# Moving two gate floors and one weight conversion in a fused attention and mixture-of-experts kernel

### What is the reference?

```python
mod = (_silu(L0_c) @ L0_wmod).reshape(L0_c.shape[0], 6, 1, -1)
sa, ca, ga, sb, cb, gb = (mod[:, 0], mod[:, 1], mod[:, 2], mod[:, 3], mod[:, 4], mod[:, 5])
ga = (2 * (ga >= 0) - 1) * jnp.maximum(jnp.abs(ga), 0.25)
gb = (2 * (gb >= 0) - 1) * jnp.maximum(jnp.abs(gb), 0.25)
h = _layernorm(x, axis=-1) * (1 + ca) + sa
x = x + ga * _L0_attn_ref(h, ...)      # layer norm, q/k/v, causal scan, projection, layer norm, FFN
h = _layernorm(x, axis=-1) * (1 + cb) + sb
x = x + gb * _L0_ffn_ref(h, ...)       # softmax gate, best two of 8 experts, relu MLP 256-1024-256
```

### What does the change do?

The floor of gate A was done before iteration 0, that of gate B at the end of iteration 0. Both now run in iteration 1, the one iteration with F and A and without G: gate A with the "plus one" of a scale row after the values are copied out, gate B after the statistics of the next group. ScalarE's conversion of expert 1's up weights is taken out of the loop and put ahead of the head of the loop's first rows; the conversion of a later expert is written at the end of the loop's body instead of its start, with the same waits.

```diff
--- before.py
+++ after.py
@@ -1076,15 +1076,19 @@
             relus_ahead(second_u)
             rows_head(third_u)
             relus_ahead(third_u)
+
+            def next_up_hi(e):
+
+                act.wait_ge(s["up_loaded"], e * 16 + 16)
+                act.activation(other(up_hi_both, e), raw_up[:], ACT.Copy).then_inc(s["up_hi_ready"], 1)
+
+            act.wait_ge(s["up_loaded"], 16)
+            act.activation(up_hi[1][:], raw_up[:], ACT.Copy).then_inc(s["up_hi_ready"], 1)
             rows_head(U0)
 
             act.wait_ge(s["table_ready"], 1)
             with experts(act) as e:
                 pairs, odd, units = expert(act, e)
-
-
-                act.wait_ge(s["up_loaded"], e * 16 + 16)
-                act.activation(other(up_hi_both, e), raw_up[:], ACT.Copy).then_inc(s["up_hi_ready"], 1)
 
                 act.wait_ge(s["relu_done"], units * MH)
                 act.activation(b1_cur[:], b1_all[:, bass.ds(e, 1), :].rearrange("p e m -> p (e m)"), ACT.Copy) \
@@ -1092,6 +1096,7 @@
                 act.wait_ge(s["act_step"], e + 3)
                 alone(act)
                 tiles_of(act, pairs, odd, units, lambda u, width, i: expert_tile(u, width))
+                next_up_hi(e + 1)
 
 
         @block.vector
@@ -1271,14 +1276,16 @@
             step(V.tensor_scalar(next_slot[:, 0:1], next_slot[:, 0:1], float(OFF), None, ALU.subtract))
             settle()
             dve.wait_ge(s["wprep"], 7)
-            dve.wait_ge(s["mod_copied"], 2)
-            floor_gate(GA, gb_bc[:], "mod_ready")
-            dve.wait_ge(s["mod_ready"], 2 * B + 1)
-
-            def gates_out():
+
+            def gate_a_out():
 
                 dve.wait_ge(s["mod_copied"], 4)
                 step(V.tensor_scalar(mod[:, :, CB, :], mod[:, :, CB, :], 1.0, None, ALU.add))
+                floor_gate(GA, gb_bc[:], "mod_ready")
+                dve.wait_ge(s["mod_ready"], 2 * B + 1)
+
+            def gate_b_out():
+
                 floor_gate(GATE_B, gb_bc[:], "mod_ready")
                 dve.wait_ge(s["mod_ready"], 2 * B + 2)
                 step(V.tensor_copy(gb_bc[:, 0, :], mod[:, 0, GATE_B, :]))
@@ -1461,6 +1468,8 @@
                 if A:
                     elu_max(i)
                     values_out(i)
+                if F and A and not G:
+                    gate_a_out()
                 if G:
                     centre_x2(i - 2, WHOLE)
                 if F:
@@ -1506,6 +1515,8 @@
                 if NEXT:
                     h_of(i + 1)
                     stats_h(i + 1)
+                if F and A and not G:
+                    gate_b_out()
                 if G:
                     slots_of(i - 2)
                     gate_weights(i - 2)
@@ -1522,8 +1533,6 @@
                         .then_inc(s["down_ready"], 1)
                 if A:
                     rest(xt2_hi, xt2_lo, [AT[1], AT[2]], "t2_hi", "t2_lo", i)
-                if first:
-                    gates_out()
                 if F and A:
                     add_residual(i - 1, 0, xr if NEXT else xr_late)
```

### What did one profiled run look like?

The page is one execution under the profiler, slowest core; times in us unless marked ns, Lnnn a source line. Parts: engine busy times, 40 slices in busy tenths (PEclk is TensorE's granted clock), DMA queues, the critical chain, the costliest instruction groups (busy, mean ns, idle before and its releaser), DMA issues.

```text
span 796.8 us, 18378 instructions
## 1 busy us (share of the span) xinstructions
PE 753.6 (95%) x5568; PEld 691.6 (87%) x5569; DVE 595.9 (75%) x1697; ACT 431.6 (54%) x883; POOL 330.3 (41%) x318
## 2 busy tenths in 40 slices
PE   9979999999999989999799999999999999999982
PEld 6657888788887968799799998999998999999982
DVE  7998888989898978878567657766577665657663
ACT  3554647474747465645454565654646466464650
POOL 3231537373737363465415223542236223213443
PEclk9979999999999999999999999999999999999997
DMA  8600204040404050266425333442245223325342
GB/s 301 214 28 1 87 1 133 0 133 0 133 0 133 0 188 25 71 194 189 88 63 153 49 58 78 129 111 44 46 109 167 47 40 53 51 36 130 68 126 67
DMA packets 52208, 70.61 MB, mean 89 GB/s; under 512 B 6736, under 2 KB 44496, under 8 KB 52176
## 3 DMA queue, kind: packets, MB, share of 16 engines
q0 software_dynamic: 18336, 35.93, 19.7%
q1 hardware_dynamic: 33296, 33.77, 13.8%
q10 hardware_dynamic: 544, 0.52, 0.2%
HBM read 44.91 MB, written 26.34 MB: 89 GB/s over the span
## 4 chain that ended last, share of the span: by engine, by line
PE 54%; DVE 18%; issue 10%; POOL 7%; DMA 4%; ACT 2%; DVEq 2%; ACTq 0%; SPq 0%; POOLq 0%
PE ff L461 5%; POOL slots L1822 5%; PE ff L467 5%; PE ff L462 5%; PE at L800 4%; PE at L798 4%; PE at L799 4%; PE at L467 3%; PE at L461 3%; PE yp L798 3%; PE at L462 3%; PE yp L799 3%; PE yp L800 3%; DMA slots<-h,pos_u 3%; DVE stats L1142 3%
## 5 line engine op out<-in xcount | busy, mean ns | idle before, releaser
L1890 POOL DMA_INDIRECT out<-xn,tok_u x70 | 120.9, 1728 | 221.3 <-DVE xn L1586 202.4
L1565 DVE TENSOR_TENSOR act_lo<-r_ring,act_hi 128x256 fp32r<-128x256 f32 (+1 forms) x256 | 114.0, 463 | 81.5 <-ACT act_hi L1059 78.9
L461 PE MATMUL ff<-xt_hi,up_hi 128*128 128x256 f32 (+3 forms) x444 | 142.7, 334 | 10.4 <-ACT act_hi L1059 3.6
L462 PE MATMUL ff<-xt_hi,up_lo 128*128 128x256 f32 (+3 forms) x444 | 137.2, 321 | 0.0
L1058 ACT ACTIVATE r_ring<-ff,b_cur 128x256 f32<-128x256 f32 (+1 forms) x128 | 66.5, 519 | 129.9 <-PE ff L467 128.5
L467 PE MATMUL ff<-xt_lo,up_hi 128*128 128x256 f32 (+3 forms) x444 | 107.1, 322 | 0.3
L461 PEld LDWEIGHTS ff<-xt_hi,up_hi 128*128 128x128 f32 x444 | 84.1, 190 | 25.4 <-issue 9.9
L462 PEld LDWEIGHTS ff<-xt_hi,up_lo 128*128 128x128 f32 x444 | 84.4, 190 | 3.3
L798 PE MATMUL at<-down_hi,act_hi 128*128 128x256 f32 x304 | 84.1, 277 | 0.0
L800 PE MATMUL at<-down_hi,act_lo 128*128 128x256 f32 x304 | 84.1, 277 | 0.0
L799 PE MATMUL at<-down_lo,act_hi 128*128 128x256 f32 x304 | 84.0, 276 | 0.0
(11 more groups left out here) (320 smaller groups left out, 2124.0 us busy)
## 6 DMA issues: line engine op xcount, KB each, us to landing
hob<-slots SPq DMA_DIRECT2D x72, 132.0 KB
raw_down<-in_w POOLq DMA_DIRECT2D x9, 1024.0 KB, 6.8
raw_up<-in_w POOLq DMA_DIRECT2D x9, 1024.0 KB, 7.8
xa<-in_x SPq DMA_DIRECT2D x16, 256.0 KB, 4.6
out<-x SPq DMA_DIRECT2D x16, 256.0 KB, 2.6
xr<-in_x SPq DMA_DIRECT2D x12, 256.0 KB
slots<-pad_rows SPq DMA_DIRECT2D x11, 264.0 KB, 5.0
out<-xn,tok_u POOLq DMA_INDIRECT x70, 3.9
```

What stands on the lines that cost most here:

```text
L461: pe.matmul(dst, lh, rh, start=(k == 0), stop=False)
L462: pe.matmul(dst, ll, rh, start=False, stop=False)
L1565: V.tensor_tensor(r_lo[:, m, 0:P * width], r_ring[:, m, 0:P * width], r_hi[:, m, 0:P * width].bitcast(F32), ALU.subtract).then_inc(s["r_sp ...
L1890: G_.indirect_dma_start(out.rearrange("b n d -> (b n) d"), bass.IndirectOffsetOnAxis(ap=tok_u[:, t:t + 1], axis=0), y[:, t, :], None, boun ...
```

### How fast was the old version?

| | |
|---|---|
| median of 3 runs | 800.31 us (798.77 to 800.69) |
| profiled execution, its own time | 798.4 us |
| its span | 796.8 us |
| TensorE matmul busy | 753.6 us (95%) |
| VectorE busy | 595.9 us (75%) |
| ScalarE busy | 431.6 us (54%) |
| GpSimd busy | 330.3 us (41%) |
| mean granted TensorE clock | 0.983 |

### Did it help?

Run time stayed within half a per cent, down by 0.48%.

| | before | after |
|---|---|---|
| median | 799.11 us (14 runs, 795.03 to 801.70) | 795.33 us (14 runs, 793.20 to 799.36) |
| ratio after to before | | 0.9952, 95% interval 0.9937 to 0.9967 |
| profiled execution's span | 796.8 us | 792.0 us |

The change makes the kernel 3.8 us faster (0.5%). A second comparison with new runs of both gave 0.9950 (0.9930 to 0.9969). In what follows a head is the high part of a matrix, a rest its low part, and a low product a matmul that reads a rest.

What follows compares the result with a forecast made beforehand. TensorE was taken to bound nearly the whole span, so only its waits counted. The terms 0.7 + 2.2 + 0.5 - 1.3 + 1.9 gave 4.0 us, so 796.3 us of 800.31, range 793.5 to 799.3.

Steps and rivals of the forecast that it cites:

- Gate A's floor, 0.7 us forecast: Start-up, first rest of xt: TensorE waited 0.80 us behind this floor; moving it was counted as 0.7 us gained.
- 2.2 us for the wait: Start-up, second rest of xt: TensorE's whole 2.24 us wait should go, as the rest could start about 3 us earlier.
- 0.5 us for the clock: After the second-rest wait, products take 0.41 instead of 0.28 us for about 3 us; part may go, counted 0.5 us.
- The floor's cost in its new place, 1.3 us lost: Second iteration: moved floor work delays the next rest of xt, which had about 0.8 us slack; counted 1.3 us lost.
- The fear that gate B would collide with GpSimd there: Second iteration: gate B costs 3 to 5 us; colliding with GpSimd, with gate A's splits, about 802 us; slower 0.06.
- The conversion ahead of the loop, 1.9 us: Loop entry: ScalarE's first conversion moves into a 6.15 us gap, so 1.9 of TensorE's 2.26 us relu wait should go.
- The conversion's new place for later experts: Loop over experts: later conversions stay at nearly the same place in ScalarE's order, so no gain was counted.

### Why was the prediction right in total and wrong in its parts?

The prediction was 796.3 us, 4.0 us faster; measured were 795.3 us and 3.8. That the total came out is luck, since two of its terms were wrong by about the same amount in opposite directions. The main cause of the gain is one: gate B's floor no longer stands in start-up between ScalarE's heads (high parts) of the second group and VectorE's rest of them (their low parts), beside two adds of GpSimd. With gate B's floor moved alone the kernel ran 4.4 us faster (ratio 0.9945, interval 0.9924 to 0.9965), with both floors and nothing else 5.5 us (0.9915 to 0.9947). In all four profiled executions with it moved the third iteration began at 86.6 to 86.8 us, in the three with it in its old place beside the adds at 91.4 to 93.1.

**Gate A's floor, 0.7 us forecast.** TensorE's wait at the first rest fell from 0.80 to 0.15 us, as forecast. In the profiled executions TensorE had lost this lead 21 us later: the low product at 45.83 us stands at 45.83 us in both, since the eight transposes ahead of it ran 1.69 us in the kernel after and 1.09 before, at a lower clock. On VectorE's side it lived on, and the second group's transposes began 0.58 us earlier (47.81, 48.39). Between the kernel with gate B's floor moved alone and the whole change, 0.40 us of it are left at the second iteration's feed-forward part and 0.15 us at the third iteration. By the runs it adds about 1 us, less than they resolve.

**Gate B's floor, 2.2 us for the wait and 0.5 us for the clock.** The wait was right: 2.24 us, all gone. The step "part of that may go too, and I count 0.5 us", for the products that run slower behind the wait, was mis-sized: in the profiled execution the lower clock cost 1.51 us there, and another 1.05 us in the transposes and products ahead of the wait. The part behind goes with the wait: where TensorE waited 2.24, 4.05 and 4.06 us for the rest (gate B's floor in its old place), its granted clock from 54 to 60 us was 0.72, 0.51 and 0.72; with the adds held (0.41 us) and in all four executions with the floor moved (no wait) it was 1.00. The part ahead cannot be put down to the floor: two of the four kernels with the floor in its old place ran that stretch at full clock and had their lower clock earlier, at 42 to 48 us (0.84 and 0.81), as all four with it moved (0.50 to 0.87). What TensorE did in the kernel before: ahead of the slow transposes at 48.39 us it was idle 1.24, 0.40 and 1.83 us within 6.6 us, and ahead of the slow products behind the wait 2.24 us.

**The floor's cost in its new place, 1.3 us lost.** About 0.6 us were lost: 5.32 us of lead before the second iteration's feed-forward part were 4.71 us in the third iteration. The fear that gate B would collide with GpSimd there (3 to 5 us) did not come true; it took 2.98 us and ended just before GpSimd's next add began at 80.45 us.

**The conversion ahead of the loop, 1.9 us.** This step failed: "1.9 us should go". TensorE's wait for the first relu did fall, from 2.26 to 0.35 us, but the time came back 4 and 7 us later as waits of 0.82 and 1.94 us for VectorE's rests of the activations. The sum priced TensorE's wait by its own length and did not ask when VectorE, next in the chain, could start: it still began its subtraction of the same weights 3.74 us after its last work (before: 3.77), the time in which it enters the loop, for which the trace names no other engine. Before, the conversion had ended 0.57 us ahead of that. With the conversion moved alone the kernel took 800.85 us against 799.66, ratio 1.0021 (1.0006 to 1.0036), no faster. With the subtraction moved ahead of the loop as well, the stretch from the first rows to the next conversion fell from 29.16 to 26.52 us; that kernel took 803.70 us all the same, since it lost more in later experts, where the moved subtraction came ahead of a rest that TensorE waits for.

So two errors cancelled: the floors were worth about 5.5 us by their own runs and not 2.1, the conversion about nothing or a small loss and not 1.9.

**What stays open.** Why the conversion moved alone is 0.5 to 2.9 us slower. From the heads of the loop's first rows to the end its profiled execution took 410.8 us, the kernel before 410.7, the whole change 411.0 in one execution and 414.0 in another, so that single traces cannot settle a difference of this size there. The 2.0 us by which its profiled execution is longer than that of before lie mostly in start-up (third iteration at 93.08 us, before 91.36), where the code is the same. There GpSimd's adds held two other steps, the "plus one" (2.51 us) and the floor's first step (2.60 us); TensorE waited 4.05 us instead of 2.24 and ran the following stretch at a granted clock of 0.51. It may be the spread of executions; whether the conversion shifts it was not shown. Nor was it shown why the runs put the floors alone at 5.5 us and the whole change at 3.8 to 4.0: their intervals overlap. The conversion's new place for later experts was forecast to change nothing, and between the whole change and before no stretch from one expert's conversion to the next, up to the eighth, differs by more than 0.6 us.

### What carries over to other kernels?

When an elementwise step of VectorE is several times longer than the same shape elsewhere in the trace, look for what GpSimd does at that moment before calling it work: here 4 us of a floor of 7.1 us were GpSimd's adds, and holding the adds alone, with nothing moved, brought 3.0 us. A wait of TensorE can cost more than its own length: look at the granted clock of the products behind it too (here 1.5 us on top of a wait of 2.2). And a wait that ends with engine X is worth its length only if the next engine in the chain is ready earlier too; read when that one could have started.

### What did the runs show of the hardware that was not expected?

Entering the loop over experts, whose tile counts are read from a table, left VectorE 3.74 to 3.98 us (the four executions with the conversion ahead of the loop) and ScalarE 3.0 to 3.3 us (all eight) without work and without another engine that the trace names. Later turns of the same loop in the kernel before left ScalarE idle 0 to 0.6 us where no transfer was waited for. What the time at the entry consists of was not shown. A VectorE instruction that GpSimd holds up is drawn as busy, not as idle: the time is in its length (2.45 against 0.43 us), and the busy share of VectorE fell from 75 to 74% for the same instructions.
